# A selective-scan kernel: the softplus sum as products with the identity, five of eight state pairs with B by ScalarE, and the auxiliary work placed at other steps

### What does this kernel compute?

```python
x_dbl = jnp.einsum('bkdl,kcd->bkcl', xs, x_proj_w)
dts, Bs, Cs = jnp.split(x_dbl, [DT_RANK, DT_RANK + D_STATE], axis=2)
delta = jax.nn.softplus(jnp.einsum('bkrl,kdr->bkdl', dts, dt_w) + dt_b[None, :, :, None])
A = -jnp.exp(A_logs).reshape(K, D_INNER, D_STATE)

def step(hst, inp):
    u_t, d_t, B_t, C_t = inp
    dA = jnp.exp(d_t[..., None] * A)
    hst = dA * hst + (d_t * u_t)[..., None] * B_t[:, :, None, :]
    y = jnp.einsum('bkdn,bkn->bkd', hst, C_t)
    return (hst, y)
```

### Which lines change?

The softplus was put together by three GpSimd passes (`low`, `log`, `delta`); one is left, and the two additions become three products with the identity that are summed in PSUM (`step_sum`), three times a unit, each read out by ScalarE with the constant as its bias (`drain_delta`), which replaces ScalarE's pass that added that constant. Five of eight pairs (15 of 24 steps) get B from ScalarE's `outer`, and three (9 steps) from VectorE; the steps with the multiply stand in third and fifth place of every five. `h` and `hc` get rings of six, and the sum over the states lags five steps. The auxiliary products stand at other steps, spread over the unit; ScalarE reads them out ahead of its outer products of that step, and runs the outer products eight steps ahead. Three small inputs share one tile, `yfwd` is loaded into `ysb`, and the loads of B and C are issued pair by pair. The core of the diff:

```diff
-HRING = 4
+HRING = 6
+CRING = 6
 ARING = 4
-YLAG = 4
-B_AT, DUT_AT = 6, 7
-X_AT = (14, 16, 18)
-YFWD_AT = 20
-SOFT_AT = (21, 23, 1, 3, 5)
-LOW_AT, LOG_AT, DELTA_AT, DU_AT = 2, 7, 11, 18
+YLAG = 5
+SP_PAIRS = 5
+MUL_PAIRS = NS // QN - SP_PAIRS
+LAST = (20, 21, 23)
+OUT_LEAD = 8
+B_AT = 0
+DUT_AT = (1, 3, 6, 8)
+DELTA_AT = (11, 13, 16)
+X_AT = (18, 20, 22)
+YFWD_AT = 21
+Y_AT = (2, 3, 5)
+SOFT_AT = (0, 3, 6, 8)
+LOW_AT, DU_AT = 6, 18
...
         def place(i):
 
-            k = i // QSTEPS
-            return k, 2 * k + i % 2, (i % QSTEPS) // 2
+            p, r = divmod(i, DG + 2)
+            if r in (2, 4):
+                m = 2 * p + r // 4
+                return SP_PAIRS + m // DG, m % DG
+            return p, r - r // 3
...
+                        src = duT[parity][:, blk, g, :, :] if pair >= SP_PAIRS else outer[(parity + pair) % 2][:, blk, g, :, :]
...
+                def step_sum(W, k):
+
+                    part = slice(k * MM, (k + 1) * MM)
+                    if k == 0:
+                        pe.wait_ge(soft_act, W * 4 + 4)
+                        wait_alone(pe, prep_step, W * 2 + 1, mark)
+                    pe.matmul(ps_x[:, :], ident[:, :], lnx[:, part], start=True, stop=False)
+                    pe.matmul(ps_x[:, :], ident[:, :], low[:, part], start=False, stop=False)
+                    pe.matmul(ps_x[:, :], ident[:, :], rl[:, part], start=False, stop=True).then_inc(aux_filled, 1)
...
+                        if i in DELTA_AT:
+                            k = DELTA_AT.index(i)
+                            pe.wait_ge(aux_drained, at + (5 + k))
+                            step_sum(U + 2, k)
...
-                        act.activation(ex[:, :], ex[:, :], ACT.Exp, scale=-1.0).then_inc(soft_act, 1)
+                        if freed is not None:
+                            act.wait_ge(prep_step, freed[0])
+                            act.wait_ge(delta_stored, freed[1])
+                        act.activation(ex[:, :], low[:, :], ACT.Exp, scale=-1.0).then_inc(soft_act, 1)
...
-                    elif k == 3:
+                    else:
                         act.activation(lnx[:, :], lnx[:, :], ACT.Ln).then_inc(soft_act, 1)
-                    else:
-                        act.wait_ge(soft_act, done + 4)
-                        act.activation(lnx[:, :], lnx[:, :], ACT.Identity, bias=ln1[:, 0:1]).then_inc(soft_act, 1)
+
+                def drain_delta(at, k):
+
+                    act.wait_ge(aux_filled, at + k + 1)
+                    act.activation(ex[:, k * MM:(k + 1) * MM], ps_x[:, :], ACT.Identity, bias=ln1[:, 0:1]).then_inc(aux_drained, 1)
...
+                        if i in Y_AT:
+                            k = Y_AT.index(i)
...
+                        if i - 1 in DELTA_AT:
+                            drain_delta(at + 5, DELTA_AT.index(i - 1))
...
+                        n0 = (i + OUT_LEAD) * (SP_PAIRS * OUTS) // STEPS
+                        n1 = (i + 1 + OUT_LEAD) * (SP_PAIRS * OUTS) // STEPS
+                        while n0 < n1:
+                            p, k0 = divmod(n0, OUTS)
+                            k1 = min(OUTS, k0 + n1 - n0)
+                            if k0 == 0:
+                                act.wait_ge(b_filled, U * STEPS + ((p - 2) * (DG + 2) + (DG + 1)))
+                            if p == SP_PAIRS and k0 == 0:
+                                act.wait_ge(aux_drained, at + 5)
+                            outer_part(p % SP_PAIRS, parity if p < SP_PAIRS else 1 - parity, k0, k1)
+                            n0 = n0 + k1 - k0
+                        if i in SOFT_AT:
+                            soft_step(SOFT_AT.index(i), U * AUX + (AUX0 - 3), U + 2, (U * 2 + PREP0, U * 48 + 96))
...
-                        if pair % 2:
+                        if pair >= SP_PAIRS:
+                            m = MUL_PAIRS * parity + pair - SP_PAIRS
...
-                            dve.tensor_tensor(ps_b[:, i % 2, :], ps_b[:, i % 2, :], brep[k % 2][:, :], ALU.mult).then_inc(mul_done, 1)
+                            dve.tensor_tensor(ps_b[:, i % 2, :], ps_b[:, i % 2, :], brep[m % 2][:, :], ALU.mult).then_inc(mul_done, 1)
...
-                        dve.wait_ge(prod_done, s + (1 + YLAG - HRING))
+                        dve.wait_ge(prod_done, s + 1)
...
-                def make_log(W, done):
-                    pool.wait_ge(soft_act, W * 5 + 5)
-                    pool.wait_ge(prep_step, done)
-                    pool.tensor_tensor(low[:, :], lnx[:, :], low[:, :], ALU.subtract).then_inc(prep_step, 1)
-
-                def make_delta(W, done):
-                    pool.wait_ge(prep_step, done)
-                    pool.tensor_tensor(delta[:, :], low[:, :], rl[:, :], ALU.add).then_inc(prep_step, 1)
...
+                def make_low(W):
+
+                    pool.wait_ge(soft_act, W * 4 + 3)
+                    pool.tensor_tensor(low[:, :], ex[:, :], low[:, :], ALU.subtract).then_inc(prep_step, 1)
+
+                def make_du(W, drained):
+                    pool.wait_ge(aux_drained, drained)
                     pool.wait_ge(xc_loaded, W * 48 + 48)
-                    pool.tensor_tensor(xu[:, :], delta[:, :], xu[:, :], ALU.mult).then_inc(prep_step, 1)
+                    pool.tensor_tensor(xu[:, :], ex[:, :], xu[:, :], ALU.mult).then_inc(prep_step, 1)
...
+                        pool.wait_ge(ysum_done, s + (1 + YLAG + DG - CRING))
+                        pool.tensor_tensor(hc[:, i % CRING, :], h[:, i % HRING, :], crep[slot(pair)][:, :], ALU.mult).then_inc(prod_done, 1)
...
+                            make_low(U + 2)
                         if i == DU_AT:
-                            make_du(U + 2, U * 4 + (PREP0 + 3))
+                            make_du(U + 2, U * AUX + (AUX0 + 8))
```

More of the change, by code:

```diff
@@ L17 @@
 STEPS = NS // QN * DG
-QSTEPS = 2 * DG
 WRAP = 7
@@ L47, in scan_phase @@
     NBLK = CH // P
-    QUARTERS = STEPS // QSTEPS
     PACK = CH + MM
-    AUX0 = 14
-    PREP0 = 8
+    OUTS = NBLK * QN
+    AUX0 = 20
+    PREP0 = 4
     with ExitStack() as ctx:
@@ L60, in scan_phase @@
         sel = sb("sel", [P, QD])
-        dt_rows = sb("dt_rows", [RK, CH])
-        dt_fold = sb("dt_fold", [2 * RK, MM])
-        dtw = sb("dtw", [2 * RK, 2 * P])
+        rows = sb("rows", [64 + 2 * RK, CH])
+        dt_rows = rows[0:RK, :]
+        b16 = rows[32:32 + NS, :]
+        dt_fold = rows[64:64 + 2 * RK, 0:MM]
+        dtw = sb("dtw", [64 + 2 * RK, 2 * P])
         dtb = sb("dtb", [P, 2])
-        b16 = sb("b16", [NS, CH])
         rates = [sb(f"rates{i}", [P, STEPS]) for i in range(2)]
@@ L164, in load_rep, with load_c, load_b @@
                         sp.dma_start(dst[n * QD:(n + 1) * QD, :], row).then_inc(signal, 16)
[L166 to L171, removed]
+                def load_c(pair, q, t0):
+                    load_rep(crep[slot(pair)], "c", q, pair * QN, t0, crep_loaded[slot(pair)])
+                def load_b(pair, i, q, t0):
+                    k = (MUL_PAIRS * i + pair - SP_PAIRS) % 2
+                    load_rep(brep[k], "b", q, pair * QN, t0, brep_loaded[k])
                 def store_delta(i):
                     rows = dram["delta"][i]
-                    sp.dma_start(rows[0:P, :], delta[:, 0:CH]).then_inc(delta_stored, 16)
+                    sp.dma_start(rows[0:P, :], ex[:, 0:CH]).then_inc(delta_stored, 16)
                     for k in range(2):
-                        sp.dma_start(rows[P:D, k * MM:(k + 1) * MM], delta[k * 64:(k + 1) * 64, CH:PACK]).then_inc(delta_stored, 16)
+                        sp.dma_start(rows[P:D, k * MM:(k + 1) * MM], ex[k * 64:(k + 1) * 64, CH:PACK]).then_inc(delta_stored, 16)
                 def load_drep(g, i):
@@ L191, in _ @@
                 load_rates(0, 0)
-                for k in range(2):
-                    load_quarter(k, 0, 0)
+                for pair in (0, 5, 1, 6):
+                    load_c(pair, 0, 0)
+                for pair in (5, 6):
+                    load_b(pair, 0, 0, 0)
                 sp.wait_ge(aux_drained, 3)
@@ L198, in _ @@
                     load_dt(1, 1, 0)
-                sp.wait_ge(prep_step, 3)
+                sp.wait_ge(aux_drained, 6)
                 store_delta(0)
@@ L203, in _ @@
                     load_drep(g, 0)
-                sp.wait_ge(aux_drained, 8)
+                sp.wait_ge(aux_drained, 11)
                 if BC:
@@ L217, in _ @@
                     load_dt(2, 2, 0)
+                sp.wait_ge(aux_drained, 17)
+                store_delta(1)
                 def load_yfwd(row, t0):
@@ L222, in load_yfwd, with products, multiplied @@
                     for k in range(2):
-                        sp.dma_start(yfwd[k * QD:(k + 1) * QD, :, :], rows[:, :, ds(t0 + k * MM, MM)]).then_inc(yfwd_loaded, 16)
+                        sp.dma_start(ysb[k * QD:(k + 1) * QD, :, :], rows[:, :, ds(t0 + k * MM, MM)]).then_inc(yfwd_loaded, 16)
                 def turn(U, i, d, before, now, after, second, third):
                     q, od, t0 = after
```

(126 more changed lines are left out.)

129 lines of the change are left out of this document (46 added, 83 removed).

### What does the profiler show before the change?

One profiled execution on the slowest core, in us unless ns is written; L12 is line 12 of the kernel. 1 busy time (PEld: TensorE's weight loads), 2 busy tenths in 40 slices (PEclk: granted clock), 3 DMA queues, 4 the chain that ended last, 5 costly groups with the idle time before them and its releaser, 6 DMA issues. The chain is left out here.

```text
span 9500.6 us, 120637 instructions
## 1 busy us (share of the span) xinstructions
PE 7510.0 (79%) x32268; PEld 3399.6 (36%) x32268; DVE 7943.3 (84%) x6373; ACT 6144.1 (65%) x10208; POOL 6042.3 (64%) x3262
## 2 busy tenths in 40 slices
PE   8997688787887888878888885698688886867777
PEld 2332344344443444444444442233244443322322
DVE  8896599999999999999999996777399998886455
ACT  2321788888888888888888884311388887112454
POOL 2222799999999999999999990000299997000000
PEclk9998799999999999999999998899799998877777
DMA  1322456565665666556565668311256666110000
GB/s 51 87 69 77 111 142 157 147 150 141 155 152 139 151 152 152 142 141 163 143 147 142 153 158 223 98 28 38 57 147 157 150 149 165 35 47 18 14 15 19
DMA packets 389638, 1087.54 MB, mean 114 GB/s; under 512 B 92696, under 2 KB 95413, under 8 KB 384515
## 3 DMA queue, kind: packets, MB, share of 16 engines
q1 hardware_dynamic: 379652, 1019.76, 43.1%
q0 software_dynamic: 8672, 58.64, 2.4%
q10 hardware_dynamic: 896, 4.72, 0.2%
HBM read 857.33 MB, written 225.53 MB: 114 GB/s over the span
## 5 line engine op out<-in xcount | busy, mean ns | idle before, releaser
L617 POOL TENSOR_TENSOR scan_hc<-scan_h,scan_crep 128x1024 f32<-128x1024 f32 x1920 | 4515.5, 2377 | 85.1 <-PE scan_ps_y L313 64.2
L562 DVE TENSOR_TENSOR_SCAN scan_h<-scan_dA,scan_carry,scan_ps_b 128x1024 f32<-128x1024 f32 x1536 | 3536.2, 2336 | 342.1 <-PE scan_ps_b L305 93.1
L419 ACT ACTIVATE scan_dA<-scan_drep,scan_rates 128x1024 f32<-128x1024 f32 x1928 | 2206.0, 1144 | 734.3 <-DVE scan_h L562 725.5
L313 PE MATMUL scan_ps_y<-scan_hc,scan_sel 128*64 128x512 f32 x7712 | 2094.3, 622 | 2.5 <-POOL scan_hc L617 2.5
L460 ACT ACTIVATE scan_outer<-scan_duT,scan_bT 128x192 f32<-128x192 f32 x5168 | 1970.4, 441 | 0.1
L305 PE MATMUL scan_ps_b<-scan_ident,scan_duT 128*128 128x128 f32 x7696 | 1059.3, 281 | 766.1 <-DVE scan_h L562 766.1
L305 PEld LDWEIGHTS scan_ps_b<-scan_ident,scan_duT 128*128 128x128 f32 x7696 | 837.4, 142 | 1397.8 <-DVE scan_h L562 1351.9
L305 PE MATMUL scan_ps_b<-scan_ident,scan_outer 128*128 128x128 f32 x7696 | 1065.3, 282 | 242.3 <-DVE scan_h L562 144.4
L554 DVE TENSOR_TENSOR scan_ps_b<-scan_ps_b,scan_brep 128x1024 f32<-128x1024 f32 x960 | 1160.0, 1208 | 33.9 <-PE scan_ps_b L305 27.0
L305 PEld LDWEIGHTS scan_ps_b<-scan_ident,scan_outer 128*128 128x128 f32 x7696 | 835.9, 142 | 958.4 <-DVE scan_h L562 543.7
L562 DVE TENSOR_TENSOR_SCAN scan_h<-scan_dA,scan_ps_b 128x1024 f32<-128x1024 f32 x384 | 861.0, 2276 | 128.3 <-PE scan_ps_b L305 91.8
(11 more groups left out here) (220 smaller groups left out, 8068.3 us busy)
## 6 DMA issues: line engine op xcount, KB each, us to landing
scan_crep<-scratch_c SPq DMA_DIRECT2D x1296, 256.0 KB, 4.9
scan_brep<-scratch_b SPq DMA_DIRECT2D x648, 256.0 KB, 6.1
scan_drep<-scratch_delta SPq DMA_DIRECT2D x492, 256.0 KB, 8.5
scratch_y<-scan_ysb SPq DMA_DIRECT2D x164, 384.0 KB, 4.5
scan_xu<-scratch_xc SPq DMA_DIRECT2D x84, 512.0 KB, 7.5
scratch_delta<-scan_delta SPq DMA_DIRECT2D x84, 512.0 KB, 7.4
scan_yfwd<-scratch_y SPq DMA_DIRECT2D x80, 384.0 KB, 7.8
scan_xu<-scratch_xc SPq DMA_DIRECT2D x168, 128.0 KB, 8.4
```

Of the source, the lines that this page charges most:

```text
L313: last = pe.matmul(ps_y[k * QD:(k + 1) * QD, g, :], sel[:, :], hc[:, i % HRING, k * MM:(k + 1) * MM], start=(pair == 0), stop=(pair == 2 * ...
L419: act.activation(dA[:, i % ARING, :], drep[parity][g][:, :], ACT.Exp, scale=rates[parity][:, col:col + 1]).then_inc(exp_done, 1)
L562: dve.tensor_tensor_scan(h[:, i % HRING, step], dA[:, i % ARING, step], ps_b[:, i % 2, step], start, ALU.mult, ALU.add).then_inc(scan_done, 1)
L617: pool.tensor_tensor(hc[:, i % HRING, :], h[:, i % HRING, :], crep[slot][:, :], ALU.mult).then_inc(prod_done, 1)
```

### How fast was the old version?

| | us |
|---|---|
| median of 3 runs | 9495.04 (9486.64 to 9510.48) |
| the profiled execution, its time | 9502.19 |
| the profiled execution, its span | 9500.6 |
| busy over the span: VectorE | 7943.3 |
| TensorE | 7510.0 |
| ScalarE | 6144.1 |
| GpSimd | 6042.3 |

### What was expected?

GpSimd was taken to bound the kernel before, and ScalarE, at 69.3 us a unit, to be fullest after. A unit of about 70.1 us instead of 72.3, times 80, takes off 176 us: 9,320 us, range 9,190 to 9,480.

### Did it help?

The edit saved 2.2% of the run time.

The changed kernel took 9287.07 us (median of 4, 9281.08 to 9289.41) against 9498.49 us of the kernel before in the same comparison: a ratio of 0.9776, 95% interval 0.9759 to 0.9793, or 211 us less. The profiled execution spanned 9287.9 us.

A forecast was written before the change was run, and what follows sets the result against it.

The forecast's parts named there:

- GpSimd sets this pace.: In the scan before the change, GpSimd is the fullest engine: busy 978 us of 1000, 70.7 us a unit of 24 steps.
- The relief: In the scan, GpSimd loses two softplus additions, 70.7 to 63.8 us a unit; VectorE loses three multiplies, 68.5 to 64.9.
- ScalarE becomes the fullest engine.: In the changed scan, 16 more outer products (6.1 us) bring ScalarE from 63.2 to 69.3 us a unit; TensorE has 67.5.
- The way to the other side: Slower kernel (chance 0.15): TensorE's sum bursts of 2.85 us hold the scan 1.6 us three times a unit; 9,710 us.
- the rival: Slower case, 0.15: in the scan, burst holds, VectorE's idle 3.8 us staying and ScalarE's waits of 1.5 make 75 a unit.
- The deeper rings loosen the others.: In the scan, deeper rings loosen the engines other than ScalarE, which can run four steps apart; no size of its own.
- The sum: Over 80 units of the scan, 72.3 us falls to about 70.1, 2.2 us each, so 176 us come off.

### Why was the prediction right in sum, and where its steps were off?

**The main cause.** The kernel gained 211 us because the two engines that held it, VectorE and GpSimd, were relieved together, and because deeper rings kept GpSimd's long passes from stalling VectorE. In the kernel before, GpSimd was busy 978 us of 1000 in the scan and VectorE 947, plus 23 us of gaps between a multiply and the scan that depends on it (165 of 0.14 us; in the trace one such multiply ends at 3701.69 us and its scan begins at 3701.83). With GpSimd's two softplus additions taken out of that kernel it gained 45 us, with three of VectorE's twelve multiplies taken out 75 us, with both 198 us. The changed kernel pays for this relief with more work on ScalarE and TensorE. With its rings put back from six buffers to four, and the lag of the sum over the states from five steps to four, it took 9397.98 us, only 95 less than the kernel before, which took 9492.74 beside it. So about 111 of the 211 us hang on the rings and the lag (116 when each time is taken as a ratio to the kernel before as timed beside it). No run parts the rings from the lag.

**"GpSimd sets this pace."** The prediction read the fullest engine as the only one that binds. This step failed: GpSimd's relief alone gave 45 us, since VectorE, 3% behind in busy time, was then busy 959 us of 1000 and nearly full with its 24 us of gaps. The sum came out because the change took work from both.

**The relief.** A unit was put at 63.8 us for GpSimd and 64.9 for VectorE; 925.47 and 938.79 of 1000 at 69.6 us a unit are 64.4 and 65.3. The Trainium skill (GPSIMD Engine Reference, section 3.1) gives 4497 ns for an add of 2048 fp32 columns on GpSimd. The rows here agree within 2%: a multiply of 1024 columns takes 2373 ns and a subtraction of 1536 columns 3461, which leads to 4549 for 2048 (an estimate: 3461 and another 1088).

**"ScalarE becomes the fullest engine."** Right by busy time: 975.68 of 1000, 67.9 us a unit, where 69.3 had been forecast. Its largest term was sized rightly: sixteen more outer products were put at 6.1 us, and their group's busy time grew by 6.2 us a unit (336.5 us over 332 scans before, 438.4 over 345 after). The whole grew by 4.7 only, because an engine's busy time counts overlaps once, and the overlap grew: the groups of ScalarE add up to 1089 us where the engine is busy 975.68, and added up to 946 where it was busy 873.61. TensorE has 66.2 us a unit where 67.5 had been forecast. ScalarE isn't the only one that binds, though. With 15 of its 80 outer products a unit left out the kernel fell to 9208.62 us, 78 less (69 by such ratios); with six of TensorE's nine sum products left out it fell to 9153.93, 133 less (128 by the ratios), and only then was ScalarE full at 991.84. TensorE is the engine that VectorE is seen to wait for, 41.8 us in 1000. Of these, 9.2 us stand behind the transposes of delta*u, where TensorE itself waits 28.9 us for ScalarE; with the outer products left out the two fell to 2.9 and 7.7. The trace of the changed kernel shows how both can bind; here are two halves of one unit, first the steps with the sums and step products, then those with the read-outs for the coming unit (columns: window, its length, then busy us of TensorE's products, its weight loads, VectorE, ScalarE and GpSimd, each with a count):

```profile
3580.60:3618.60 38.00, 38.00 (x177) 18.06 (x174) 34.91 (x18) 36.07 (x71) 36.00 (x23) 1.00 0.84 203
3618.60:3649.60 31.00, 28.22 (x166) 15.12 (x166) 29.64 (x16) 31.00 (x56) 27.65 (x17) 1.00 0.38 96
```

TensorE is busy all 38.00 us of the first half and ScalarE all 31.00 us of the second, which fits a unit that is held by one and then by the other, so that a cut on either side takes its half only. That is read from busy time and waits, and no run took both cuts at once. In windows of the same length one unit earlier the two are 37.13 of 38 and 31.00 of 31.

**The way to the other side.** It was that bursts of 2.85 us on TensorE hold the scan 1.6 us three times a unit, on top of the idle time there was. A burst followed in the trace of the changed kernel takes 2.68 us, and such bursts do hold the scan: VectorE's waits right behind them are 19.1 us in 1000, 1.3 us a unit where 4.8 were feared. One reason shows at that burst: it begins at 3520.30, but the buffer for the next fill comes free only near 3521.03, when the first of two scans of 2.29 us from 3518.74 ends. So 0.7 us of the burst cost nothing, where the rival let all of it run after the buffer was free. All of VectorE's waits for TensorE are 41.8 us in 1000, 2.9 us a unit against 1.0 before. The rest of the rival did not come either: VectorE's waits for GpSimd (14.1 us in 1000 before) vanished instead of staying, and ScalarE's waits for the sums are 5.6 us in 1000, 0.4 a unit where 1.5 had been put. VectorE's idle time as a whole rose from 3.8 to 4.3 us a unit.

**"The deeper rings loosen the others."** Right, and under-told: it stood in half a sentence without a price, and the rings with the lag are worth about 111 us (116 by the ratios). What they cover are GpSimd's own long passes. With rings of four VectorE waits 31.3 us in 1000 for GpSimd to free a buffer of h, and every one of these waits stands behind a GpSimd pass of 1536 columns: 1.66 us a unit behind the softplus pass of 3.45 us, which itself waits for ScalarE, and 0.58 us behind delta*u. With rings of six the same passes stand, and VectorE does not wait for GpSimd. With rings of four GpSimd also waits 44.9 us for TensorE, 34.8 of them behind the softplus sums, but VectorE's waits for GpSimd don't follow these. VectorE's waits for all engines then are 31.3 + 17.6 + 10.4 + 2.6 = 61.9 us in 1000 against 41.8; 20 in 1000 of some 5,600 us of scan is 113 us, the difference measured.

**The sum.** Forecast 70.1 us a unit, measured 69.6; forecast 176 us less, measured 211. The error of the pace (one engine where there were two) cost nothing, because the forecast took the new floor from the loads after the change. That 70.1 came so close is in part luck: ScalarE's load was forecast 1.4 us too high, and its idle time came to 1.7 us a unit where the forecast had left 0.8.

**Not told apart.** Whether the new order of long and short steps and the places of the auxiliary products gain anything by themselves was not tried, nor whether deeper rings would have helped the kernel before. The waits of TensorE's weight loads for ScalarE's read-outs of the transposed B and delta*u hardly fell with them: 56.9 us in 1000 before, 54.5 after. The waits of the products themselves for these read-outs grew, from 9.6 to 28.9.

### What carries over to other kernels?

Before crediting one engine with the pace, count the second fullest with its gaps ahead of dependent instructions: here 978 against 947 and 23, and relief of one alone gave 45 or 75 us, of both 198. When work is moved to an engine that stands inside the loop, price the length of its burst against the slack of the step behind it, and count as slack also what passes before the buffer behind the burst is free. Then look whether each ring covers the longest single pass of the engine that frees it: here four buffers did not cover a GpSimd pass of 3.45 us and the wait ahead of it, and six did.

### What was not expected of the hardware?

- A multiply of one column on VectorE took 155 ns, against 1209 for 1024 columns; three of the twelve became such multiplies where the kernel before was run with both engines relieved. Cutting an instruction to one column leaves that much of it.
- A product of 128 output columns and 512 positions held TensorE for 0.85 to 0.97 us (from start to start in the changed kernel), while the two products of 64 output columns each of the sum over the states took 1.01 us together from the first start to that of the product behind them. A product of half the output columns cost about half the time, though each has the same 512 positions; the two write to different partitions of the output.
